# A sandwich transformer layer on eight cores: the output projection and its layer norms moved into the last head pair's batches and the FFN's first chunk

## The edit

`WO_BY_BATCH` gives 28 of the last pair's batches two half contractions (4 matmuls each) of one half tile of the output projection, in psB bank 2. Tiles 14 and 15 come in the FFN's first chunk. VectorE copies each half to `x1` and takes the statistics from there. GpSimd computes the scale factors (with a power of -0.5), the normalised rows, the residual and the second norm; ScalarE has no part in it. The transposes of tiles 0 to 3 are in the last pair's batches, and those of tiles 4 to 15 behind steps 5 to 16 of the first chunk. Buffers are laid out anew (`rowbuf` takes the place of `ybuf` and `xres`), and the rows of x and the first gate and up weights are loaded when the last weight is converted, `wd` in steps 4 to 10 of the first chunk. The old stage in the programs of TensorE, ScalarE, VectorE and GpSimd is gone. The core of the diff:

```diff
+WO_BY_BATCH = {}
+for _j, _first in enumerate((3, 7, 11, 15, 19, 23, 30)):
+    _parts = [(i, h, p) for i in (2 * _j, 2 * _j + 1) for h in range(2) for p in range(2)]
+    for _k in range(4):
+        WO_BY_BATCH[_first + _k] = _parts[2 * _k:2 * _k + 2]
+X2_BY_BATCH = {27: 0, 28: 1, 29: 2, 34: 3}
+STATS2_BY_BATCH = {15 + k: k for k in range(4)}
+NWO_ATT = 28
...
+def last_pair_batch(n):
+    return n - (NG - 1) * BATCHES_PER_GROUP
...
+        x2t = sb(ffn, "x2t", [128, 4, DC, 512], BF16)
+        hT = sb(ffn, "hT", [128, HC, 512], BF16)
+        sil = sb(ffn, "sil", [128, 2, 512], BF16)
+        sb(ffn, "ffn_hole", [128, 576], F32)
+        rowbuf = sb(ffn, "rowbuf", [128, 2, D], F32)
+        xn2 = sb(ffn, "xn2", [128, 2, D], BF16)
         gu = sb(ffn, "gu", [128, 4, 2, DC, 128], BF16)
...
+            sp.wait_ge(w_cv, len(WUNITS))
+            load_row(0)
+            load_row(1)
...
+                    if c == 0 and hc in (4, 6, 8, 10):
+                        if hc == 4:
+                            sp.wait_ge(wo_ok, 2 * NOWN)
+                        k = (hc - 4) // 2
+                        sp.dma_start(out=wd[:, 6 * k:6 * k + 6, :],
+                                     in_=wdb[6 * k:6 * k + 6].rearrange("h p d -> p h d")
+                                     ).then_inc(wd_ld, 16)
...
+            def row_scales(k, i, chain):
+                p.tensor_scalar(veps[:, k, i:i + 1], mvr[:, k, i, 1:2], EPS_L, None, ALU.add)
+                p.tensor_scalar(nmean[:, k, i:i + 1], mvr[:, k, i, 0:1], -1.0, None,
+                                ALU.mult).then_inc(pool_chain, 1)
+                p.wait_ge(pool_chain, chain + 1)
+                p.tensor_tensor(rsr[:, k, i:i + 1], veps[:, k, i:i + 1], minus_half[:],
+                                ALU.pow).then_inc(pool_chain, 1)
+                p.wait_ge(pool_chain, chain + 2)
+                return chain + 2
+            def residual(i, chain):
+                p.wait_ge(st1_ok, i + 1)
+                chain = row_scales(0, i, chain)
+                p.tensor_scalar(x1[:, i, :], x1[:, i, :], nmean[:, 0, i:i + 1],
+                                rsr[:, 0, i:i + 1], ALU.add, ALU.mult).then_inc(pool_chain, 1)
+                p.wait_ge(pool_chain, chain + 1)
                 p.wait_ge(xr_ld[i % 2], 16 * (i // 2 + 1))
-                p.wait_ge(y_ok, i + 1)
-                p.tensor_tensor(x1[:, i, :], ybuf[:, i % 2, :], xres[:, i % 2, :],
+                p.tensor_tensor(x1[:, i, :], x1[:, i, :], rowbuf[:, i % 2, :],
                                 ALU.add).then_inc(x1_ok, 1)
+                return chain + 1
+            def normalized(i, chain):
+                p.wait_ge(st2_ok, i + 1)
+                chain = row_scales(1, i, chain)
+                if i >= 2:
+                    p.wait_ge(tp2_ok, i - 1)
+                p.tensor_scalar(xn2[:, i % 2, :], x1[:, i, :], nmean[:, 1, i:i + 1],
+                                rsr[:, 1, i:i + 1], ALU.add, ALU.mult).then_inc(xn2_ok, 1)
+                return chain
+            chain = 0
+            for i in range(NOWN - 2):
+                chain = residual(i, chain)
+                if 5 <= i < 9:
+                    chain = normalized(i - 5, chain)
+            for i in range(4, NOWN):
+                chain = normalized(i, chain)
+                if i < 6:
+                    chain = residual(NOWN - 6 + i, chain)
...
+            def out_project(i, h, part, bank):
+                for c in range(4 * part, 4 * part + 4):
+                    m = t.matmul(psB[:, bank, :], oall[:, c, i * 128:(i + 1) * 128],
+                                 wout[:, c, h * 512:(h + 1) * 512],
+                                 start=(c == 0), stop=(c == DC - 1))
+                if part == 1:
+                    m.then_inc(wo_ok, 1)
+            def x2_transposes(i, at):
+                t.wait_ge(xn2_ok, i + 1)
+                bank = psB[:, at, :].bitcast(BF16)
+                for dc in range(DC):
+                    m = t.transpose(bank[:, dc * 128:(dc + 1) * 128],
+                                    xn2[:, i % 2, dc * 128:(dc + 1) * 128], identb[:])
+                m.then_inc(tp2_ok, 1)
...
+                nb = last_pair_batch(b)
+                for i, h, part in WO_BY_BATCH.get(nb, ()):
+                    unit = 2 * i + h
+                    if part == 0:
+                        if unit == 0:
+                            t.wait_ge(w_cv, WINDEX[("wo", DC - 1)] + 1)
+                        else:
+                            t.wait_ge(wo_ev, unit)
+                        if h == 0 and i % 2 == 0:
+                            t.wait_ge(oall_ok, NSB * (NG - 1) + i // 2 + 1)
+                        if unit == 24:
+                            t.wait_ge(x2_ok, 3)
+                    out_project(i, h, part, 2)
+                if nb in X2_BY_BATCH:
+                    i = X2_BY_BATCH[nb]
+                    if i == 0:
+                        t.wait_ge(wo_ev, 24)
+                    elif i == 3:
+                        t.wait_ge(wo_ev, NWO_ATT)
+                    else:
+                        t.wait_ge(x2_ok, i)
+                    x2_transposes(i, 2)
+                weighted(b)
...
+            def between(hc):
+                if hc == 0:
+                    to_cols(NG - 1, NSB - 1)
+                elif hc in (1, 2):
+                    if hc == 1:
+                        t.wait_ge(oall_ok, NG * NSB)
+                    for h in range(2):
+                        unit = 2 * (NOWN - 3 + hc) + h
+                        if hc == 2:
+                            t.wait_ge(wo_ev, unit - 1)
+                        elif h == 0:
+                            t.wait_ge(x2_ok, 4)
+                        for part in range(2):
+                            out_project(NOWN - 3 + hc, h, part, 2 - h)
+                elif 5 <= hc <= 16:
+                    i = hc - 1
+                    if i >= 5:
+                        t.wait_ge(x2_ok, i)
+                    x2_transposes(i, 3)
...
+            def row_stats(k, i, chain, ok):
+                for hf in range(2):
+                    m = v.bn_stats(bsr[:, k, i, hf, :], x1[:, i, hf * 512:(hf + 1) * 512])
+                m.then_inc(dve_chain, 1)
+                v.wait_ge(dve_chain, chain + 1)
+                v.bn_aggr(mvr[:, k, i, :], bsr[:, k, i, :, :]).then_inc(ok, 1)
+                return chain + 1
+            def keep_projected(i, h, bank, chain):
+                v.wait_ge(wo_ok, 2 * i + h + 1)
+                v.tensor_copy(x1[:, i, h * 512:(h + 1) * 512], psB[:, bank, :]).then_inc(wo_ev, 1)
+                if h == 0:
+                    return chain
+                v.wait_ge(wo_ev, 2 * i + 2)
+                return row_stats(0, i, chain, st1_ok)
+            def second_stats(i, chain):
+                v.wait_ge(x1_ok, i + 1)
+                return row_stats(1, i, chain, st2_ok)
+            def keep_x2(i, bank):
+                v.wait_ge(tp2_ok, i + 1)
+                v.tensor_copy(x2t[:, i // 4, :, (i % 4) * 128:(i % 4) * 128 + 128],
+                              psB[:, bank, :].bitcast(BF16).rearrange("p (d c) -> p d c", d=DC)
+                              ).then_inc(x2_ok, 1)
...
+                nb = last_pair_batch(b)
+                for i, h, part in WO_BY_BATCH.get(nb, ()):
+                    if part == 1:
+                        chain = keep_projected(i, h, 2, chain)
+                if nb in STATS2_BY_BATCH:
+                    chain = second_stats(STATS2_BY_BATCH[nb], chain)
+                if nb in X2_BY_BATCH:
+                    keep_x2(X2_BY_BATCH[nb], 2)
+            chain = normalize_slot(NG - 1, NSB - 1, chain)
...
+            def between(hc, chain):
+                if hc == 0:
+                    copy_slot(NG - 1, NSB - 1)
+                elif hc in (1, 2):
+                    for h in range(2):
+                        chain = keep_projected(NOWN - 3 + hc, h, 2 - h, chain)
+                if 1 <= hc <= 12:
+                    chain = second_stats(hc + 3, chain)
+                if 5 <= hc <= 16:
+                    keep_x2(hc - 1, 3)
+                return chain
```

More of the change, by code:

```diff
@@ L146, in build_program @@
         x2_ok = sem("x2_ok")
+        pool_chain = sem("pool_chain")
         gu_ld = [sem(f"gu_ld{k}") for k in range(4)]
@@ L175, in build_program @@
         wgh_sb = sb(top, "wgh_sb", [128, DC, H], BF16)
+        on = sb(top, "on", [128, 2, 2, 128], BF16)
+        rg = sb(top, "rg", [128, 2, 2, 2], F32)
+        minus_half = sb(top, "minus_half", [128, 1], F32)
+        bsr = sb(top, "bsr", [128, 2, NOWN, 2, 6], F32)
+        mvr = sb(top, "mvr", [128, 2, NOWN, 2], F32)
+        veps = sb(top, "veps", [128, 2, NOWN], F32)
+        rsr = sb(top, "rsr", [128, 2, NOWN], F32)
+        nmean = sb(top, "nmean", [128, 2, NOWN], F32)
         att = ExitStack()
@@ L300, in sp_program, with load_row, load_gu @@
             store_unit(len(WUNITS) - 1)
[L303 to L306, removed]
+            def load_row(i):
```

(118 more changed lines are left out.)

32 lines of the change are left out of this document (7 added, 25 removed).

## The program it belongs to

```python
def attn(tokens, norm_w, Wq, Wkv, Wout, Wg):     # 16 heads of 64, causal
    x = rmsnorm(tokens, norm_w)
    q, (k, v) = x @ Wq, split(x @ Wkv)
    a = softmax(causal(q @ k.T / 8)) @ v
    return (sigmoid(x @ Wg) * a) @ Wout
def ffn(x, w_gate, w_up, w_down):                # int8-range int32 weights / 127
    return (silu(x @ wg.T) * (x @ wu.T)) @ wd.T  # hidden 3072
x = x + layernorm(attn(layernorm(x)))
x = x + layernorm(ffn(layernorm(x)))             # x is [4, 4096, 1024], f32
```

## Where the time went without the edit

| what | value |
|---|---|
| median of 3 runs | 1379.13 us (1379.03 to 1380.68) |
| the profiled execution, its own time | 1380.09 us |
| its span (slowest core, core 3) | 1378.5 us |
| spans of the eight cores | 1370.9 to 1378.5 us |
| busy: TensorE / ScalarE / VectorE / GpSimd | 90% / 53% / 36% / 12% |
| PE busy, 592 to 668 us | 75.46 of 76.00 us |
| PE busy, 668 to 744.7 us | 59.05 of 76.70 us |
| PE busy, 744.7 to 846 us | 71.90 of 101.30 us |
| PE busy, 846 to 963 us | 109.05 of 117.00 us |

### Its profile

One profiled execution on the slowest core, in us unless ns is written; L12 is line 12 of the kernel. 1 busy time (PEld: TensorE's weight loads), 2 busy tenths in 40 slices (PEclk: granted clock), 3 DMA queues, 4 the chain that ended last, 5 costly groups with the idle time before them and its releaser, 6 DMA issues.

```text
span 1378.5 us, 31439 instructions; the slowest of 8 cores (1370.9 to 1378.5 us)
## 1 busy us (share of the span) xinstructions
PE 1244.4 (90%) x12672; PEld 712.3 (52%) x12672; DVE 493.4 (36%) x1045; ACT 731.6 (53%) x842; POOL 169.3 (12%) x127
## 2 busy tenths in 40 slices
PE   2889989999899998999977677899899989998997
PEld 1565756657566585666743333344344434443443
DVE  5865353442524325333312665112211221122113
ACT  4758878788687887888896444111211121112111
POOL 2034131230312205000000332000000000000000
PEclk9999999999999999999999999999999999999999
DMA  8778455190642708000002336552244134313411
GB/s 264 229 209 249 129 153 171 41 273 12 192 132 80 244 3 258 20 2 2 2 2 92 92 92 204 177 153 66 87 153 153 46 116 152 129 46 126 151 45 61
DMA packets 52237, 165.84 MB, mean 120 GB/s; under 512 B 5760, under 2 KB 6016, under 8 KB 52096
## 3 DMA queue, kind: packets, MB, share of 16 engines
q1 hardware_dynamic: 52096, 163.83, 38.3%
HBM read 136.55 MB, written 27.26 MB: 119 GB/s over the span
## 4 chain that ended last, share of the span: by engine, by line
PE 75%; ACT 7%; DVE 6%; issue 5%; DMA 3%; POOL 2%; SPq 1%; DVEq 0%; ACTq 0%; POOLq 0%
PE psA L562 23%; PE psB L584 12%; PE psB L421 11%; PE psA L463 10%; PE psB L411 9%; PE psB L494 8%; ACT pt L628 4%; POOL x L376 2%; DVE pt L770 2%; DMA gu<-gub 1%; DVE bst_sb L818 1%; DMA xt<-x 1%; ACT ybuf L646 1%; PE psB L509 1%; PE psA L391 1%
## 5 line engine op out<-in xcount | busy, mean ns | idle before, releaser
L628 ACT ACTIVATE pt<-psA 128x1024 bf16<-128x1024 f32 x576 | 527.4, 981 | 112.5 <-PE psA L463 109.1
L562 PE MATMUL psA<-x2t,gu 128*128 128x512 bf16 x1536 | 341.6, 386 | 21.1 <-DVE hT L862 13.7
L562 PEld LDWEIGHTS psA<-x2t,gu 128*128 128x128 bf16 x1536 | 152.0, 99 | 209.2 <-issue 34.4
L463 PE MATMUL psA<-qt,kt 64*128 64x256 bf16 (+1 forms) x2304 | 189.9, 268 | 20.3 <-ACT pt L628 15.7
L421 PE MATMUL psB<-xatt,wsl 128*128 128x512 bf16 x768 | 199.6, 391 | 2.8 <-DVE kt L723 2.3
L494 PEld LDWEIGHTS psB<-vg,pt 128*128 128x128 bf16 x4352 | 171.4, 98 | 51.8 <-issue 18.2
L494 PE MATMUL psB<-vg,pt 128*128 128x65 bf16 x4352 | 188.5, 194 | 9.2 <-DVE pt L770 9.2
L677 ACT ACTIVATE sil<-psA 128x512 bf16<-128x512 f32 x96 | 56.9, 597 | 261.4 <-PE psA L562 261.3
L862 DVE TENSOR_TENSOR hT<-sil,psA 128x512 bf16<-128x512 bf16 x96 | 65.7, 687 | 287.3 <-ACT sil L677 287.2
L584 PE MATMUL psB<-wd,hT 128*128 128x512 bf16 x768 | 166.4, 379 | 0.0
L411 PE MATMUL psB<-wsl,xatt 128*128 128x128 bf16 x2048 | 133.6, 219 | 0.2
(11 more groups left out here) (55 smaller groups left out, 560.9 us busy)
## 6 DMA issues: line engine op xcount, KB each, us to landing
gu<-gub SPq DMA_DIRECT2D x96, 512.0 KB, 3.6
xt<-x SPq DMA_DIRECT2D x32, 512.0 KB, 6.5
stage<-wqkv SPq DMA_DIRECT2D x24, 512.0 KB, 6.2
stage<-wgate SPq DMA_DIRECT2D x24, 512.0 KB, 5.9
stage<-wup SPq DMA_DIRECT2D x24, 512.0 KB, 5.8
gub<-wbf SPq DMA_DIRECT2D x48, 256.0 KB, 4.6
stage<-wdown SPq DMA_DIRECT2D x24, 512.0 KB, 5.7
xres<-x SPq DMA_DIRECT2D x16, 512.0 KB, 3.4
```

What stands on the lines that cost most here:

```text
L463: m = t.matmul(psA[:, 2 * k + h, kk * nq:kk * nq + nq], kt[pr, g % 2, kb * 128:(kb + 1) * 128], qt[pr, g % 2, q0:q0 + nq], start=True, sto ...
L562: m = t.matmul(psA[:, 2 * (n % 2) + w, :], gu[:, n % 4, w, dc, :], x2t[:, dc, c * 512:(c + 1) * 512], start=(dc == 0), stop=(dc == DC - 1))
L628: a.activation(out=dst, in_=src, func=AF.Exp, scale=0.125)._wait_ge(qk_ok, tile + 1).then_inc(exp_ok, 1)
```

## Expected

Exponentials paced the last pair and a ring of engines the output projection, neither keeping TensorE busy. 61 us less, minus 7.2 and 5.5 us in the first chunk and 2 us net, gives 46 us: 1,333 us, range 1,322 to 1,347.

## Timing with the edit

Faster: a run takes 4.0% less time than it did.

The changed kernel took 1324.56 us, the median of four runs (1323.24 to 1325.66), against 1379.29 us before: a ratio of 0.9601, with a 95% interval of 0.9584 to 0.9617. That is 54.7 us less, where 46 us were forecast; the time lies in the forecast range. Executions in which one die ran at a lower clock are left out of all ratios and of the times given here.

A forecast was written before the change was run, and what follows sets the result against it.

The forecast's parts named there:

- 46 us were forecast: Whole kernel: 61 us earlier FFN start, less 7.2 and 5.5 us of moved work, less 2 us net.
- The ring, not TensorE: Output projection: evacuation, GpSimd add, statistics and root pace its 16 tiles at 6.0 us each, 3.61 us being matmuls.
- A batch with projection work: Last head pair: 28 batches take about 3.0 us each, TensorE-bound, eight stay at 1.76 us; pair 98 us instead of 63.
- the FFN starts 61 us earlier: End of last pair: FFN starts at about 778 us instead of 839.3, 61 us less.
- The first chunk gets 12.7 us of TensorE work: FFN's first chunk: two tiles add 7.2 us and nine more tiles' transposes 5.5 us, leaving 48 us of gain.
- I take off 2 us net: TensorE's single-bank waits for VectorE and masks queued behind statistics, against the FFN start's former waits: 2 us net loss.
- GpSimd needs about 5 us for a residual and 3 us for a second norm: Last pair: GpSimd does both norms; two batches give a tile 6 us, which fits, narrowly in the middle.
- The feared way to a slower kernel: GpSimd's scalar operations and small steps cost twice as much, outlasting the first chunk: about 1,405 us; chance of slower 0.05.

## Looking back

### Why the prediction was nearly right, and which steps missed

The main cause of the measured 54.7 us: the output projection no longer runs as a ring, in which TensorE waited tile after tile for the norms of the others (VectorE's statistics, ScalarE's root and scaled eviction, GpSimd's add), 24.4 us for ScalarE's scaled evictions alone on core 3, and most of it now runs while ScalarE takes exponentials in the last head pair. From the last head pair's start to the FFN's start the kernel took 160.4 us before and 103.8 us after. With the projection in a stage of its own behind the last pair, but with the new norms and with the weight refills not held up, that stretch took 121.5 us and the kernel 1346.5 us. Over the stretch and the FFN's first chunk together it is 254.7 us before, 220.2 us with that separate stage, and 200.0 us after. So breaking the ring, with two tiles moved into the chunk, is worth 34.5 us, and the place beside the exponentials, which the title names first, 20.2 us. The kernel as a whole gained less than the stretch's 57 us because the first chunk grew by 2 us.

- *The ring, not TensorE, set the output projection's pace (6.0 us a tile with 3.6 us of matmuls).* Right. In the stage of its own without the ring, seven tiles ran in 24.3 us, 3.5 us each.
- *A batch with projection work becomes TensorE-bound at 3.0 us, the pair lasts 98 us, and the FFN starts 61 us earlier.* The batch is right: 2.8 to 3.1 us where it does not wait. The pair is under-sized, and the FFN starts 56.6 us earlier. The transposes of tiles 0 to 3 moved into the pair and were put at nothing: 1.8 us. And TensorE's waits for VectorE stood in the sum only within a net of 2 us, and were 7.3 us in the pair on core 3: 3.5 us for masks, 2.0 us for copies of the projected halves, 1.8 us for a normalised slot. An estimate from these: 28 batches at 2.9 us, the other eight at 1.76 us, 1.8 us and 7.3 us make 104 us, and core 3 took 103.2 us. Some 2.5 us of the pair is GpSimd's: with its two long residual passes cut to one column the pair took 101.3 instead of 103.8 us. With the passes whole, a product of VectorE over 4 columns waits for the end of a GpSimd add over 1024, 2.12 us instead of 0.16 us. The Trainium skill states in "SBUF — State Buffer", section "Who interferes with whom", that a VectorE instruction with two SBUF inputs contends with a GpSimd instruction that reads SBUF, and that one with at most one SBUF input does not, outside VectorE's two-port modes. The trace agrees in both halves: the product reads two SBUF tiles and was held, while the 36 statistics over one tile took 683 ns each in the pair, with the passes whole and with them cut.
- *The first chunk gets 12.7 us of TensorE work and grows by that.* This is the step that missed, by 10.8 us. The work was added: 10.9 us by start-to-start times (3.45 us a tile, not 3.61, and 0.45 us a tile's transposes, not 0.61). But the old chunk of 94.3 us had only 84.2 us of TensorE's work, and the other 10 us stood in the sum only within a net of 2 us: 3.0 us of waiting for a norm of ScalarE, 1.9 us for the gated product, on seven cores 1.8 to 5.6 us for weights (on core 0 a second 1.6 us for the gated product), and matmuls at half pace after the first of them (granted clock 0.50 for 2 us). In the new chunk the norms of its rows are done before it starts, and waits are down to 1 us. The new order of the weight loads does not remove the waits by itself: put alone into the old kernel it changed nothing (ratio 1.0001). That the moved work was paid for in the main shows when 5.2 us of it are taken out again: the chunk shortens by 3.0 us.
- *I take off 2 us net for TensorE's waits for VectorE against the waits that the FFN's start had before.* Both sides were several times larger than a net 2 us suggests, and the net has the other sign: some 7 us of waits in the pair, and 9 us won in the chunk.
- *GpSimd needs about 5 us for a residual and 3 us for a second norm, which fits, narrowly.* Right: 5.3 us and 2.7 us in the trace. The room is smaller than 2.35 us a tile: with the add done twice the kernel took 26 us more, 19 us of it in the first chunk and 6 us in the pair, where VectorE's masks took 741 instead of 442 ns each. The feared way to a slower kernel, GpSimd at twice its cost, is thus real as a mechanism: less than half of that extra cost would have eaten half of the gain. The forecast's 1,405 us for it is too low by its own terms: 860 us and the 116 us of the chunk's norms and residuals end at 976 us, 38 us behind the old chunk's end at 937.6 us, which makes some 1,418 us.

That the total was only 8.4 us off owes something to luck, as the errors offset in part. The chunk was charged 10.8 us too much and 2 us were taken off besides, against 4.4 us too little for the stretch before it: 46 + 10.8 + 2 - 4.4 is 54.4 us, and 54.7 us were measured. Without the error on the stretch the time would have been about 1,320 us, below the forecast range.

What stays open: which part of the old chunk's 10 us each of its kinds of wait is worth by itself, as only the order of the loads was tried, and only alone; whether the changed kernel would gain from the other order of its loads; and how much of the 34.5 us is the broken ring and how much the two tiles in the chunk's former waits, as these were not taken apart.

### What to carry to other kernels

Before work is moved into a stage, write down the stage's length minus the bottleneck engine's own work there, start to start: the difference is waits or a lower clock, and a change that alters what they wait for can return them, as 9 of 10 us here. Split an expected gain in two before believing its headline: a ring through several engines that is broken up (34.5 us here, with the two tiles moved into the chunk) and idle time that is filled (20.2 us) are different remedies, and the first needs no clever placement. When an engine with little slack gates loads in an in-order queue, put the loads that the bottleneck needs ahead of the waiting ones: in the kernel with the projection in a stage of its own, TensorE waited 10.2 us for weights that stood behind 13 loads of rows waiting for GpSimd, and with another order of the loads that kernel was 11 us faster. And before GpSimd gets more work, look at VectorE's instructions with two SBUF inputs: they became slower (masks 741 instead of 442 ns), though VectorE stood idle for none of GpSimd's semaphores.

### What the runs showed of the hardware that was not expected

A product of VectorE over 128 x 4 elements took 2.12 us on all eight cores (2.11 to 2.13), when it was issued 0.24 us after a GpSimd add over 128 x 1024 had begun; it ended 0.02 us after the add. With the add over one column it took 0.17 us. The order of the two starts matters. A product that began 0.07 us before a GpSimd pass over 1024 columns took its usual 0.16 us (core 3, 705.50 against 705.57 us). And where a GpSimd pass began just behind a mask of VectorE, the pass was the longer one, 1.60 to 1.65 us instead of 1.20 us on all eight cores. On core 3:

```profile
736.26 1.63 POOL L432 TENSOR_SCALAR xn<-x,nmean,rsr 128x1024 bf16<-128x1024 f32 x1 [0.18 <-POOL rsr L409]
```

It began 0.11 us after two masks of VectorE, which took their usual 0.75 us.

TensorE's granted clock fell on one core and not on another after the same wait. These are the windows of core 0 around it (window, length, then busy time and instructions of each engine, granted clock, DMA share, GB/s):

```profile
744.00:747.60 3.60, 1.90 (x28) 1.14 (x26) 3.29 (x6) 2.58 (x3) 3.11 (x4) 1.00 0.00 0
747.60:751.60 4.00, 3.72 (x18) 1.68 (x19) 0.80 (x3) 0.06 (x1) 0.57 (x1) 0.62 0.46 135
```

and of core 3:

```profile
741.00:744.00 3.00, 1.23 (x27) 0.89 (x25) 2.88 (x3) 1.94 (x2) 2.71 (x4) 1.00 0.00 0
744.00:748.00 4.00, 3.78 (x38) 2.01 (x38) 2.05 (x5) 0.83 (x1) 0.43 (x1) 1.00 0.42 135
```

Both had idled for nearly 1.8 us (1.76 us and 1.77 us). On core 0 the clock was then 0.62 on average, so part of the time at the lower of its levels, 1.2 GHz, and eight projection matmuls took 3.24 us; on core 3 it stayed at 2.4 GHz and eight took 1.89 us. The last pair is 104.8 us on the one and 103.2 us on the other. Cores 2 and 5 went as core 0 did (3.27 and 3.18 us for the eight, pairs of 105.1 and 104.9 us), the other four as core 3; why, no run here shows.
